# An attention and mixture-of-experts tower on one core: the even unit's transposes of the softmax weights stand one iteration earlier

**Profile.** One profiled execution on the slowest core, in us unless ns is written; L12 is line 12 of the kernel. 1 busy time (PEld: TensorE's weight loads), 2 busy tenths in 40 slices (PEclk: granted clock), 3 DMA queues, 4 the chain that ended last, 5 costly groups with the idle time before them and its releaser, 6 DMA issues.

```text
span 2215.4 us, 59856 instructions
## 1 busy us (share of the span) xinstructions
PE 2146.9 (97%) x18560; PEld 2046.7 (92%) x18560; DVE 1754.6 (79%) x5497; ACT 1345.3 (61%) x5244; POOL 786.6 (36%) x1179
## 2 busy tenths in 40 slices
PE   3699999999999999999999999999999999999997
PEld 3599999999999999999999999989999999999997
DVE  5688788888788788788888788878788888788775
ACT  4576556666555676556676556666556676556672
POOL 3133333433333333333333333433333333323323
PEclk9599999999999999999999999999999999999998
DMA  6011111011111011110011110011110011110000
GB/s 172 22 33 38 37 36 30 11 31 36 36 36 31 8 33 36 36 34 26 17 31 36 36 35 26 15 31 36 36 32 23 17 36 36 36 33 24 14 21 10
DMA packets 60803, 72.25 MB, mean 33 GB/s; under 512 B 14820, under 2 KB 46820, under 8 KB 60760
## 3 DMA queue, kind: packets, MB, share of 16 engines
q1 hardware_dynamic: 51544, 63.02, 10.5%
q0 software_dynamic: 9216, 8.69, 1.7%
HBM read 28.78 MB, written 8.55 MB: 17 GB/s over the span
## 4 chain that ended last, share of the span: by engine, by line
PE 95%; issue 1%; DMA 1%; ACT 1%; DVE 1%; POOL 1%; SPq 0%; POOLq 0%; DVEq 0%; ACTq 0%
PE ps L494 28%; PE ps L512 15%; PE ps L422 14%; PE ps L425 8%; PE ps L445 7%; PE ps L470 7%; PE ps L453 7%; PE ps L529 5%; PE ps L530 2%; PE ps L385 2%; PE ps L367 1%; DMA qk<-in_L_ffn_router_w_dram 1%; DMA h<-in_x_dram,idx 1%; ACT p L637 0%; PE ps L377 0%
## 5 line engine op out<-in xcount | busy, mean ns | idle before, releaser
L1206 POOL TENSOR_TENSOR h_lo<-th,h_hi 128x348 fp32r<-128x348 f32 x384 | 356.2, 945 | 459.4 <-ACT h_hi L656 458.4
L494 PE MATMUL ps<-yT,w_hi 128*128 128x348 f32 x1536 | 496.2, 324 | 0.0
L637 ACT ACTIVATE p<-ps,nmx 87x87 f32<-87x87 f32 x1536 | 487.0, 335 | 12.0 <-DVE nmx L875 10.9
L494 PE MATMUL ps<-yT,w_rest 128*128 128x348 f32 x1536 | 370.5, 323 | 0.0
L512 PE MATMUL ps<-w_down,h_hi 128*116 128x384 f32 x1152 | 331.2, 343 | 0.0
L637 ACT ACTIVATION_READ_ACCUMULATOR p<-ps,nmx 87x1 f32 x1536 | 320.3, 209 | 0.0
L494 PEld LDWEIGHTS ps<-yT,w_hi 128*128 128x128 f32 x1536 | 292.3, 190 | 0.0
L1147 POOL DMA_INDIRECT h<-in_x_dram,idx x96 | 126.3, 1316 | 458.0 <-issue 426.0
L494 PE MATMUL ps<-yT,w_lo 128*128 128x348 f32 x768 | 277.3, 361 | 6.1 <-DVE th L897 4.1
L494 PEld LDWEIGHTS ps<-yT,w_rest 128*128 128x128 f32 x1536 | 269.9, 189 | 0.0
L512 PE MATMUL ps<-w_down,h_lo 128*116 128x256 f32 x1152 | 260.8, 281 | 0.0
(11 more groups left out here) (133 smaller groups left out, 4814.3 us busy)
## 6 DMA issues: line engine op xcount, KB each, us to landing
v<-vt SPq DMA_DIRECT2D x64, 240.0 KB
xt<-in_x_dram SPq DMA_DIRECT2D x32, 336.0 KB
v<-vt SPq DMA_DIRECT2D x64, 144.0 KB
out_dram<-acc SPq DMA_DIRECT2D x32, 252.0 KB
v<-vt SPq DMA_DIRECT2D x64, 48.0 KB
v<-vt SPq DMA_DIRECT2D x64, 39.0 KB
v<-vt SPq DMA_DIRECT2D x64, 30.0 KB
h<-in_x_dram,idx POOLq DMA_INDIRECT x96, 4.0
```

What stands on the lines that cost most here:

```text
L494: last = mm(dst, w[:, c0:c0 + 128], yT[:, xk, :], start=(k == 0), stop=(k == 4))
L637: af(p[:, u % 2, b, :], ps[0:KEEP, u % 2, b * KEEP:(b + 1) * KEEP], ACT.Exp, scale=-1.0, bias=nmx[:, u // 2 % 2, u % 2, b:b + 1], accum_ou ...
L1206: q.tensor_tensor(h_lo[:, c, :], th[:, c % 4, :], h_hi[:, c, :].bitcast(F32), ALU.subtract).then_inc(S["h_los"], 1)
```

**Old kernel.**

| what | value |
|---|---|
| time, median of 3 runs | 2215.61 us (2214.83 to 2219.05) |
| profiled execution: time, span | 2217.13 us, 2215.4 us |
| granted TensorE clock, mean | 0.986 |
| TensorE matmul busy | 2146.9 us (97%) |
| VectorE busy | 1754.6 us (79%) |
| ScalarE busy | 1345.3 us (61%) |
| GpSimd busy | 786.6 us (36%) |
| idle of TensorE before gate and up (L494) that VectorE's L897 ended | 4.1 us |
| idle of TensorE before the transposes (L453) that ScalarE's copy ended | 3.8 us |

**Computes.**

```python
def reference(x, ...):
    h = _L0_tok_ref(x, gamma, beta, w, b)              # keep the top 87 tokens of 125
    h = h + _L0_attn_ref(_layernorm(h), w_qkv, w_out, b_out)
    h = h + _L0_ffn_ref(_layernorm(h), ...)

# attention
dots = einsum('bhnd,bhmd->bhnm', q, k) * SCALE
attn = softmax(dots, axis=-1)
out = einsum('bhnm,bhmd->bhnd', attn, v)

# one expert, dense over all tokens; the routed ones are weighed by the router's top 2 of 3
silu(x @ gw) * (x @ uw) @ dw
```

**Change tried.** The transposes of the even unit 2k move from the iteration k+1, where they stood between the scores and the even chunk of gate and up, to the end of iteration k, between the odd chunk and the product with V. The instructions, their number, their waits and the programs of the other engines are the same.

```diff
                         scores(g, k)
                     if nxt and k == 0:
                         select(g + 1)
-                    if attn and k >= 1:
-                        transpose_p(g, 2 * k - 2)
                     if ffn:
                         gate_up(g + -1, 2 * k, attn) if k < PH else down(g + -1, 0)
                         if k == PH:
@@
                         gate_up(g + -1, 2 * k + 1, attn) if k < PH else down(g + -1, 2)
                         if k == PH:
                             down(g + -1, 3)
+                    if attn and k < PH:
+                        transpose_p(g, 2 * k)
                     if attn and k >= 1:
                         weigh_v(g, k - 1, nxt)
```

**Forecast.** The prediction took TensorE, busy 97% of the span, to bound the kernel. A loss of 14 us in the full steps and 2 us in the first step led to 2230 us, range 2210 to 2246; slower 0.68.

**After the run.** Run time went up by 0.7%.

| kernel | median | runs | ratio to before, 95% interval |
|---|---|---|---|
| before | 2217.26 us (2214.83 to 2219.05) | 4 | |
| changed | 2232.75 us (2230.16 to 2234.51) | 4 | 1.007 (1.0052 to 1.0087) |

The change makes the kernel slower by 15.5 us, 0.7%. The profiled execution took 2234.51 us with a span of 2232.7 us, 17.3 us more than before; granted clock 0.984 (0.986 before).

A forecast was written before the change was run, and what follows sets the result against it.

The forecast's parts named there:

- come too early for VectorE: Full steps: without the even transposes the odd chunk could start 2.72 us after the scores, before VectorE ends at 2.76 us.
- a shortage of 0.04 us: Odd chunk's wait for VectorE in full steps: a slack of 0.29 us becomes this shortage.
- 0.05 to 0.15 us for the answer and the weights: Odd chunk, full steps: estimated time added until the wait is answered and the first weights are in.
- an iteration of 5.70 to 5.77 us: Full steps: forecast time from scores to scores, against 5.59 us before.
- its sum then used 0.09: Full steps: likely loss of 0.09 us an iteration, over 31 steps of five iterations, making 14 us.
- the start of the odd chunk: Full steps: forecast at about 2.90 us after the scores, against 3.05 us before.
- the 2.80 to 2.87 forecast: Full steps: us from the odd chunk's start to the next scores with the transposes in it, 2.54 before.
- 0.26 to 0.33 us beside the product with V: Even transposes' cost at their new place; strongest faster case: 0.07 us less an iteration and wait answered at once, 2206 us.
- premise that the full steps run without a recorded stall: Full steps: TensorE's order was taken to run with no recorded stall, TensorE being busy 97% of the span.
- five iterations at about 0.9 us: First step: product with V waits for the even unit's division and 0.7 us of transposes, five times about 0.9 us.
- The gain at the step's end: First step: some 2 us taken off at its end, leaving a first-step loss of 2 us.
- Full steps 14 us forecast: Full steps: total forecast loss over 31 steps of five iterations at a likely 0.09 us.

**Why the prediction was right in its outcome, and where a step missed.**

**Main cause: a wait on VectorE in each iteration of the full steps, which the even transposes had covered at their old place.** The prediction said that the odd chunk of gate and up (the second of an iteration's two) would come too early for VectorE, whose work on the chunk two before must end first. It did. VectorE's chain starts with the row maxima of the iteration's scores, so its end stays where it was, 2.76 us after the scores; without the 0.33 us of even transposes TensorE gets to the odd chunk before that. In the changed kernel the chunk's first weight load starts 0.05 us after VectorE's last operation on that earlier chunk ends (1014.58 against 1014.53), and the iteration takes 5.67 us instead of 5.59. Five iterations in 31 full steps at 0.08 us make 12 us; the whole step, in which the parts around these five give back 0.04 us, takes 66.63 us instead of 66.27, which makes 11.2. The traces show 11.9 us more in the full steps, about 1 us of it from a longer stretch at half clock behind a wait for data that both kernels have; with the change made in the full steps alone the kernel took 10.8 us more. With the row maxima cut to half their columns in the changed kernel the time fell by 11.6 us, the iteration to 5.59 us; the same cut in the kernel before left its full step at 66.27 us and lowered the time by 2.2 us, within the noise.

**The size of the wait was put too high.** The prediction reckoned a shortage of 0.04 us, added 0.05 to 0.15 us for the answer and the weights, and came to an iteration of 5.70 to 5.77 us, 0.11 to 0.18 more than before; its sum then used 0.09, below its own range. Measured: 5.67 us, 0.08 more. The step that was mis-sized is the start of the odd chunk: forecast 2.90 us after the scores, measured 2.81. The answer took 0.05 us, the lower end, and the weights little more: the chunk's first matmul starts with its load (1014.58 both), and transposes to chunk went from 0.26 to 0.33 us, 0.07 in all. From that start to the next scores it took 2.86 us, within the 2.80 to 2.87 forecast. As to weight loads running ahead, the Trainium skill (TensorE: Matmul & The Clock Gate, section "Step-by-step: what each phase is for") says that TensorE pulls them ahead of matmuls in flight. The trace agrees where nothing holds them: in the changed kernel the loads of the odd transposes start at 1014.10 and their matmuls at 1014.25, while a matmul of the chunk before (1014.10 for 0.32 us) still runs.

**The place itself is neutral.** The prediction put the transposes at 0.26 to 0.33 us beside the product with V. They take 0.40 us there, but the odd chunk is followed by transposes after 1.70 us where the product with V followed it after 1.78. As forecast they find their weights ready in the full steps: no wait is booked for them there. With the wait gone (short row maxima in both) a full step takes 66.25 us in the new order and 66.27 in the old. The prediction's premise that the full steps run without a recorded stall is not quite so: two waits of about 2 us are booked there, in every kernel here.

**The first step was mis-sized: 2 us forecast, 5.5 us in the trace.** The prediction had five iterations at about 0.9 us, less 2 us at the end of the step; that is 2.5 us, and it called it 2. The mechanism holds: in the changed kernel the product with V (98.83) stands behind even transposes that waited 2.31 us for the division of the same iteration (98.02), and an iteration takes 6.78 us instead of 5.79. The five cost 1.0 to 1.2 us each, 5.4 in all. The gain at the step's end was the term that failed: 0.5 us instead of 2. The prediction gave no reason for the 2 us. In the trace ScalarE copies the last even transposes only behind its copy of the product with V (100.31, then 100.66), so the odd transposes waited 1.00 us for it, and the last product with V came 4.5 us late (4.9 counted from the step's first scores). The other 1.0 us up to the next step's first chunk comes from TensorE's granted clock: it is 0.50 in this step from 60 us on, 1.2 GHz, and rose to full later in the output projection. The Trainium skill (TensorE: Matmul & The Clock Gate, section "What's actually happening") names these two levels, 1.2 and 2.4 GHz; by the shares 0.50 and 1.00 the trace agrees. That the later rise belongs to the change is not shown: in the kernel before with short maxima, whose first step is unchanged, it came later still. Alone, the change in the first step cost 3.7 us (interval 2.2 to 6.2); taken back alone, it gave 4.7 us; with short maxima in the full steps of both kernels, the two orders were 6.1 us apart.

**The two errors offset each other.** Full steps 14 us forecast against 11.9 in the traces, first step 2 against 5.5. The forecast loss of 16 us (which on 2215.6 us makes 2231.6, put down as 2230) stands against a measured 15.5: the nearness of 2230 to 2232.75 us is partly luck.

**What stays open.** About 1 us of the first step's loss in the trace and about 1 us of that in the full steps come with longer stretches at half clock. Their length also differs between kernels that are alike in that place, and no run separated it from the change of order.

**What to carry to other kernels.**

When an item is moved out from between a producer and a later consumer, look for the chain that starts at the producer and ends at the consumer on another engine: the item may have been its cover. Compare the slack of that wait (here 0.29 us) with the length of what is moved (0.33 us). A loss like this, 0.07 us a time, is not booked as a wait by the profile; it shows in the start-to-start times of one iteration and in how closely a weight load follows the other engine's end. Look too at the steps at the edges of the pipeline, where the work that hides a latency is missing: one such step had a quarter to a third of the loss (3.7 us of 15.5 by the runs, 5.5 of 17.3 in the traces).

**What the runs showed of the hardware.**

- A wait of TensorE on VectorE was answered in 0.05 us: end of the elementwise operation 1014.53, first weight load 1014.58, and the same lag at the other odd chunks of the full steps.
- The time from a run of small matmuls to the next kind of work depends on what comes next: four transposes took 0.26 us to a chunk of 128x128 weights and 0.40 us to the product with V with its 87x64 weights, whose first load starts with its matmul and not ahead of it (both at 1016.68 in the changed kernel).
- In the changed kernel the granted clock fell to 0.50 at about 60 us, after a stretch (56 to 60 us) in which TensorE was busy for 1.21 of 4 us. It stayed there for the rest of the first step (busy for 26.17 of the 46 us from 54 to 100 us) and rose in the unbroken work of the output projection. In the kernels here that rise came 3.0 to 5.8 us after the projection's start, also where the work before it was the same; 2.1 us later was worth about 1.0 us.
- One gap in otherwise unbroken matmul work was enough for a stretch at half clock: 1.8 us of waiting before 735.80 in the kernel before was followed by some 3.4 us of it, 2.3 us before 745.09 in the changed one by some 6.8 us. Wait and clock together made these two steps 3.6 and 5.4 us longer than the usual ones. It did not follow every time: behind a gap of 2.3 us (1472.5 to 1474.7) in the kernel with the new place in the first step alone the clock stayed at 1.00.
